# Half of the query projection moved into the attention, and a new order of its first steps

### What is the reference?

```python
qkv = x @ w_qkv                                  # queries, keys, values of all heads
ck = relu(kb.reshape(b, KV, nc, CDIM) @ k_cw1 + k_cb1) @ k_cw2 + k_cb2   # one key per 16 tokens
cv = relu(vb.reshape(b, KV, nc, CDIM) @ v_cw1 + v_cb1) @ v_cw2 + v_cb2
csim = einsum('bhgnd,bhjd->bhgnj', q, ck) * SCALE          # plain queries
c_out = einsum('bhgnj,bhjd->bhgnd', softmax(mask(csim)), cv)
imp = softmax(csim[..., 1:].mean(axis=2))                  # which blocks matter
sel_vals, sel_idx = top_k(imp, 8)
rq, rk = rope(q), rope(k)
fsim = einsum('bhgnd,bhnjd->bhgnj', rq, selected(rk)) * SCALE
ssim = einsum('bhgwid,bhwjd->bhgwij', rq, window(rk)) * SCALE
gates = sigmoid(x @ w_gate + b_gate)
out = gates[0] * c_out + gates[1] * f_out + gates[2] * s_out
x = x + out @ w_out
```

### Which lines change?

- project_a makes only the queries of units 0 to 3 (Q_ORDER 0 and 1), and writes their plain parts first. Those of units 4 to 7 are made in attention_a: matmuls on TensorE, copies and casts on ScalarE, the rotation and the differences on GpSimd, in buffers shared with the probabilities.
- The compressed keys' second matmul gives 48 rows at once (its weights are repeated six times), and the split is written straight into Kc, instead of by six DMAs. Compressed values are written straight into Vc.
- The gates' exponential moves into attention_a, their reciprocal into that of the softmax sums.
- Unit 0's compressed operands are loaded early, its others at the start of attention_a.
- The order of the first steps: comp and imp of unit 0 with its whole selection, then its windows and fine maxima. comp and imp of unit 1 go into round 0, with those of unit 2.
- A_probs has 12 buffers instead of 6, and the ternary weights are cut in place.

The diff, cut:

```diff
@@ project_a, SyncE
+                for i in range(2):
+                    sp.wait_ge(dve.sem, dve.at(0, f"l{i}"))
+                    write_queries(sp, S, i, 0, split[:, i, 0:3], A["s_qp"][0])
+                sp.wait_ge(A["s_qp"][0], 32)
+                load_compressed(sp, I, S, A, 0)
...
-                for row, part in enumerate(K_PARTS):
-                    sp.dma_start(A["Kc"][DA * row:DA * row + DA], cks[:, part]).then_inc(A["s_cmp"], 16)
-                write_queries(3)
-                sp.wait_ge(s_kd, 32)
-                load_unit(sp, I, S, A, 0)
@@ project_a, VectorE
-                nc.vector.tensor_tensor(cks[:, 2].rearrange(flat), ckres[:].rearrange(flat), cks[:, 1].rearrange(flat),
-                                        ALU.subtract).then_inc(dve.sem, 1)
+                nc.vector.scalar_tensor_tensor(out=A["Kc"][0:R_MAX].rearrange(flat), in0=middle, scalar=less[:, 1:2],
+                                               in1=ckres[:].rearrange(flat), op0=ALU.mult, op1=ALU.add).then_inc(dve.sem, 1)
...
-                nc.vector.reciprocal(g, g).then_inc(s_gate, 1)
@@ ring_round
     if r == -2:
-        return compressed
+        return compressed(w) + importance(w)
     if r == -1:
-        out = windows + compressed[:-1] + [(0, "turn bias", v, 0), (0, "turn max1", v, 0)] + compressed[-1:]
+        return turns(v) + windows(v, 0, QT) + fine(v, ())
+    if r == 0:
+        pace = SEL_PACE_SECOND[1:]
+        return (compressed(v) + importance(v) + windows(v, 0, 4, pace[0:4]) + compressed(w, pace[4:8])
+                + windows(v, 4, 5) + turns(v)[:1] + windows(v, 5, QT) + importance(w)
+                + fine(v, SEL_PACE[1:], w)[:3] + turns(v)[1:] + fine(v, SEL_PACE[1:], w)[3:])
@@ attention_a, SyncE
+                load_f(0)
+                comp_mask_rows(sp, I, units[1], s_lc[1])
                 sp.wait_ge(s_clc[1], 1)
                 load_c(1)
                 bias_and_comp_max(0)
+                key_and_place_rows(sp, I, units[1], s_lf[1])
+                load_f(1)
+                for z in range(2):
+                    sp.wait_ge(late_pool.sem, late_pool.at(0, f"low{z}"))
+                    write_queries(sp, S, 2 + z, 0, split[z][:, 0:3], A["s_qp"][1])
+                    sp.wait_ge(late_pool.sem, late_pool.at(0, f"rlow{z}"))
+                    write_queries(sp, S, 2 + z, 3, split[z][:, 3:6], A["s_qr"][1])
                 fine_and_window_max(0)
+                comp_mask_rows(sp, I, units[2], s_lc[2])
+                sp.wait_ge(s_clc[2], 1)
+                load_c(2)
                 bias_and_comp_max(1)
@@ attention_a, TensorE
+                def late_queries(z):
+                    f, n = Q_ORDER[2 + z]
+                    for swap in range(2):
+                        for k in range(2):
+                            last = nc.tensor.matmul(psum[:, SCORE_BANK + 2 * z + swap, :], wq[:, k, swap, P * f:P * f + P],
+                                                    xnT[:, n, k, :], start=(k == 0), stop=(k == 1))
+                        last.then_inc(late_pe.sem, 1)
...
                     if at < 0:
+                        if tag == "turn bias":
+                            late_queries(0)
                         stream(tag, u, i)
+                        if tag == "turn max1":
+                            late_queries(1)
+                            te.wait_ge(A["s_c"], 16 * CONSTANTS)
@@ attention_a, ScalarE
                     if at < 0:
+                        if tag == "turn bias":
+                            late_copies(0)
+                        if tag == "turn max2":
+                            late_copies(1)
+                            late_casts(0)
+                            late_casts(1)
                         between(tag, u, i)
+                sc.wait_ge(late_pool.sem, late_pool.at(0, "rlow1"))
+                sc.wait_ge(A["s_qp"][1], 32)
+                sc.wait_ge(A["s_qr"][1], 32)
@@ attention_a, GpSimd
                     if tag == "imp":
                         select(u)
+                        if u == 0:
+                            late_pool_work(0)
+                            late_pool_work(1)
+                            po.wait_ge(late_pe.sem, late_pe.at(0, "S1"))
+                            po.wait_ge(late_pool.sem, late_pool.at(0, "rlow1"))
+                            clear_comp_rows(nc.gpsimd, units[2], s_clc[2])
+                            clear_other_rows(nc.gpsimd, units[2], s_clr[2])
```

More of the change, by code:

```diff
@@ L120, in sparse_buffers @@
         "Vc": m.sb("A_Vc", [P, UA, VW]),
-        "s_c": sems("a_constants_loaded"),
-        "s_qd": [sems(f"a_queries_written{f}") for f in range(2)],
-        "s_cmp": sems("a_compressed_keys_written"), "s_vc": sems("a_compressed_values_written"),
+        "Q2": m.sb("Q2", [P, 2, GA, N], BF16), "Qc2": m.sb("Qc2", [P, GA, N], BF16),
+        "s_c0": sems("a_first_constants_loaded"), "s_c": sems("a_constants_loaded"),
+        "s_qp": [sems(f"a_plain_queries_written{f}") for f in range(2)],
+        "s_qr": [sems(f"a_roped_queries_written{f}") for f in range(2)],
+        "s_kd": sems("a_keys_written"), "s_vs": sems("a_shifted_values"), "s_mem": sems("a_memory_values_loaded"),
     }
@@ L138, in unit_buffers, with late_operands, write_queries @@
             "K": m.sb(f"K{p}", [P, 3, PAD + N], BF16)}
-UNIT_ROWS = 3
+FIRST_CONSTANTS, CONSTANTS = 3, 5
+def late_operands(A):
+    q = A["Q2"][:].rearrange("p z g t -> p (z g t)").bitcast(F32)
+    w = A["Qc2"][:].rearrange("p g t -> p (g t)").bitcast(F32)
+    return (q[:, 0:4 * GRP].rearrange("p (n k t) -> p n k t", n=2, k=2),
+            q[:, 4 * GRP:8 * GRP].rearrange("p (f t) -> p f t", f=2),
+            w[:, 0:2 * GRP].rearrange("p (k z c) -> p k z c", k=2, z=2))
+def write_queries(sp, S, i, first, parts, sem):
+    f, n = Q_ORDER[i]
+    sp.dma_start(S["qd"][first:first + 3, f * P:f * P + P, GRP * n:GRP * n + GRP].rearrange("s p t -> p s t"),
+                 parts).then_inc(sem, 16)
 def comp_mask_rows(eng, I, U, sem):
@@ L269, in project_a @@
[L269 to L276, removed]
@@ L307, in _ @@
                 load("comp", b2k[:], I["k_cb2"][:])
-                load("comp", b2v[:], rows(I["v_cb2"], 0, [(0, NBLK), (1, DA)]))
+                load("comp", b2v[:], rows(I["v_cb2"], 0, [(0, P), (1, DA)]))
                 load("comp", memk[:], I["mem_ck"][:])
-                load("mem", cv[NBLK - 1:NBLK], I["mem_cv"].rearrange("(o h) d -> o h d", o=1))
+                load("comp", less[:], I["ck_less"][:])
                 for n in range(2):
@@ L330, in _ @@
[L330 to L334, removed]
+                bf = lambda name: I[name].bitcast(BF16)
+                sp.dma_start(A["identb"][:], bf("identb")).then_inc(A["s_c0"], 16)
+                sp.dma_start(A["Kc"][R_MAX:P], bf("kc_rows").unsqueeze(1).broadcast_to([P - R_MAX, UA, NBLK])).then_inc(A["s_c0"], 16)
@@ L364, in _ @@
[L364 to L367, removed]
+                    write_queries(sp, S, i, 3, split[:, i, 3:6], A["s_qr"][0])
+                write_keys(0)
+                write_keys(1)
+                for name, src in (("caus_q", bf("causal_q")), ("caus_k", bf("causal_k")), ("ownb", I["own_bias"])):
+                    sp.dma_start(A[name][:], src).then_inc(A["s_c"], 16)
@@ L369, in _ @@
+                sp.wait_ge(s_cls, 3)
+                for row in (NBLK - 1, P - 1):
+                    sp.dma_start(A["Vc"][row:row + 1, :, 0:DA], I["mem_cv"].rearrange("(o h) d -> o h d", o=1)).then_inc(A["s_mem"], 16)
+                sp.wait_ge(A["s_qr"][0], 32)
+                sp.wait_ge(A["s_kd"], 32)
             @block.tensor
@@ L390, in _ @@
                 te.wait_ge(s_w["proj"], 4 * 16)
[L391 to L399, removed]
+                for i in range(2):
+                    te.wait_ge(act.sem, act.at(0, f"vk{i}1"))
+                    te.wait_ge(dve.sem, dve.at(0, f"g{i}1"))
                     f, n = Q_ORDER[i]
@@ L405, in queries, with keys @@
                         last.then_inc(pe.sem, 1)
[L406 to L410, removed]
+                def keys(n):
+                    for swap in range(2):
+                        for k in range(2):
+                            last = nc.tensor.matmul(bank(K_BANK[n] + swap)[0:64], wk[:, k, swap, :], xnT[:, n, k, :],
+                                                    start=(k == 0), stop=(k == 1))
+                        last.then_inc(pe.sem, 1)
+                keys(0)
                 for kind in range(2):
-                    te.wait_ge(dve.sem, dve.at(0, ("gk", "gv")[kind]))
+                    te.wait_ge(act.sem, act.at(0, ("kvk", "kvv")[kind]))
                     for h in range(HA):
@@ new lines, in key_middle @@
+                def key_middle(n):
+                    sc.wait_ge(dve.sem, dve.at(0, f"ke{n}"))
+                    nc.scalar.copy(ksplit[:, n, 1, :], kres[:, n, :]).then_inc(act.sem, 1)
+                plain_high(0)
+                plain_middle(0)
+                plain_high(1)
```

(119 more changed lines are left out.)

305 lines of the change are left out of this document (143 added, 162 removed).

### What does the profiler show before the change?

The page is one execution under the profiler, slowest core; times in us unless marked ns, Lnnn a source line. Parts: engine busy times, 40 slices in busy tenths (PEclk is TensorE's granted clock), DMA queues, the critical chain, the costliest instruction groups (busy, mean ns, idle before and its releaser), DMA issues. The chain is left out here.

```text
span 860.8 us, 19749 instructions; the slowest of 8 cores (843.7 to 860.8 us)
## 1 busy us (share of the span) xinstructions
PE 683.4 (79%) x6504; PEld 347.3 (40%) x6504; DVE 508.0 (59%) x1143; ACT 382.7 (44%) x712; POOL 108.8 (13%) x215
## 2 busy tenths in 40 slices
PE   3951256798998968989989999977957489998758
PEld 2421132343444424344444443326843244453246
DVE  3675459575776756668767767124454587774032
ACT  1240000354665645556646667762214026666621
POOL 4066400010110200211102110210100000000000
PEclk9975558788999989899989999998988669999979
DMA  8737510601311253013112100008001210300000
GB/s 173 151 112 174 116 50 0 103 23 46 51 41 30 38 146 50 17 46 55 41 25 38 28 3 3 2 3 181 2 0 49 67 37 2 85 2 2 1 0 25
DMA packets 27849, 43.44 MB, mean 50 GB/s; under 512 B 9449, under 2 KB 20041, under 8 KB 25913
## 3 DMA queue, kind: packets, MB, share of 16 engines
q1 hardware_dynamic: 26802, 37.70, 20.1%
q10 hardware_dynamic: 887, 4.46, 2.5%
q0 software_dynamic: 64, 0.03, 0.1%
HBM read 31.70 MB, written 5.77 MB: 44 GB/s over the span
## 5 line engine op out<-in xcount | busy, mean ns | idle before, releaser
L1070 ACT ACTIVATE A_probs<-A_psum 128x512 f32<-128x512 f32 x384 | 222.5, 596 | 168.4 <-PE A_psum L979 96.4
L1152 DVE TENSOR_REDUCE A_max<-A_psum 128x1 f32<-128x512 f32 (+3 forms) x304 | 189.1, 655 | 70.2 <-PE A_psum L909 49.3
L904 PE MATMUL A_psum<-K,Q 128*128 128x512 bf16 (+3 forms) x384 | 112.8, 344 | 21.5 <-issue 10.5
L979 PE MATMUL A_psum<-Q,K 128*128 128x512 bf16 x256 | 100.8, 399 | 0.8
L2210 DVE TENSOR_REDUCE B_max<-B_psum 128x1 f32<-128x512 f32 x128 | 81.0, 686 | 22.4 <-PE B_psum L2058 21.4
L2192 ACT ACTIVATE B_probs<-B_psum 128x512 f32<-128x512 f32 x128 | 72.0, 596 | 43.9 <-PE B_psum L2058 43.0
L1018 PE MATMUL A_psum<-A_probs,Vf 128*32 128x256 f32 x1024 | 85.8, 408 | 0.0
L904 PEld LDWEIGHTS A_psum<-K,Q 128*128 128x128 bf16 x384 | 33.0, 99 | 84.1 <-issue 71.0
L1148 DVE TENSOR_REDUCE A_max<-A_psum 128x4 f32<-128x512 f32 x64 | 43.3, 686 | 24.5 <-PE A_psum L894 24.0
L2058 PE MATMUL B_psum<-B_Kb,B_Q 128*128 128x512 bf16 (+3 forms) x128 | 47.1, 368 | 12.4 <-PEq L1703 10.4
L873 PE MATMUL A_psum<-A_Kc,Qc 128*128 128x64 bf16 x256 | 15.9, 230 | 48.2 <-DMA Qc<-in_zero_rows 27.0
(11 more groups left out here) (279 smaller groups left out, 1086.9 us busy)
## 6 DMA issues: line engine op xcount, KB each, us to landing
Q<-qd SPq DMA_DIRECT2D x42, 128.0 KB
Q<-A_biasT SPq DMA_DIRECT2D x8, 512.0 KB, 4.5
qd<-p_split SPq DMA_DIRECT2D x4, 768.0 KB, 5.0
B_Dk<-in_b_dk SPq DMA_DIRECT2D x8, 384.0 KB
K<-kd SPq DMA_DIRECT2D x42, 48.0 KB
Qc<-qd SPq DMA_DIRECT2D x7, 192.0 KB
X<-in_x SPq DMA_DIRECT2D x4, 256.0 KB, 5.4
rope_q<-in_rope_q SPq DMA_DIRECT2D x1, 1024.0 KB, 14.1
```

The costliest lines, as they stand in the source:

```text
L904: last = nc.tensor.matmul(o[:, g, :], Q[p][:, 0, g0 + g, P * t:P * t + P], K[p][:, 0, PAD + lo:PAD + lo + n], start=(g == 0), stop=True, s ...
L979: last = nc.tensor.matmul(out, K[p][:, 0, PAD + P * kt:PAD + P * kt + P], Q[p][:, 0, 2 * gp:2 * gp + 2, 2 * P * T:2 * P * (T + 1)], start= ...
L1070: nc.scalar.activation(probs[:, k % NP, :], psum[:, SCORE_BANK + k % 2, :], ACT.Exp, scale=SCALE_A).then_inc(s_p, 1)
L1152: op = nc.vector.reduce_max(dst, src[:, 0:ng * n].rearrange("p (g k) -> p g k", g=ng), AX)
```

### How long did it take before?

| | |
|---|---|
| median of 3 runs | 859.3 us (852.37 to 862.42) |
| the profiled execution | 862.37 us, span of its slowest core 860.8 us |
| PE (TensorE) busy | 683.4 us, 79% |
| DVE (VectorE) busy | 508.0 us, 59% |
| ACT (ScalarE) busy | 382.7 us, 44% |
| POOL (GpSimd) busy | 108.8 us, 13% |

### What happened to the run time?

Run time went down by 4.1%.

The median of 9 runs after the change was 828.0 us, beside 858.72 us before. The ratio is 0.9589 with a 95% interval of 0.9514 to 0.9664, so about 35 us less (29 to 42). A second timing of the same kernel, on another occasion, gave 0.9518 (0.9438 to 0.9598). Some executions on 8 cores have a die at a lower clock; ratios, and the ranges of times given further down, leave them out, which is why a ratio and the quotient of two medians can differ.

The account below looks back on a forecast made before the run. The prediction took the first projection, until 76.8 us, and unit 0's maxima waiting for transfers to bound the region of the change. 33 us saved and 9 us given back made 859 - 33 + 9 = 835 us, range 822 to 850.

Parts of the forecast that it names:

- The start of attention A near 60 us, 16 us earlier: End of the first phase: with half the query projection and other work moved out, attention A begins 16 us earlier.
- Another 17 us from the order of the first steps: Before the first probabilities: unit 1's compressed scores and their wait no longer stand between; 17 us, net of late query matmuls.
- 9 us given back in round 0: Round 0 also makes compressed scores and importance for units 1 and 2: 4.5 us TensorE, 14 us VectorE, charged 9 us.
- The strongest way to the other side: Late queries' writes, ahead of unit 0's maxima rows in SyncE's queue, hold first probabilities until about 155 us: about 869 us.
- the first term: First probabilities near 123 us, 33 us earlier, from attention A's earlier start (16 us) and the order of first steps (17 us).
- the second: The 9 us charged for round 0's added compressed scores and importance for units 1 and 2.

Follow-up runs that it names:

- two edits: Changed kernel with units 3 to 7's Q and K loads cut to 64 columns, or their Q transfers paced by waits for probability banks: 0.9570 and 0.9577 of before.

### Why was the prediction right in direction and short in size?

The main cause of the outcome: the first probabilities come 44 us earlier (156.4 to 112.1 us), of which 16.5 us go back in the first unit's stage; units 1 to 7 add a gain of 4 us in one trace and 19.5 us in another. Three parts of the change share the 44 us. The new order of the first steps, alone in the kernel before, moved them to 140.5 us and the time to 0.9806 of before. With the loads of units 1 and 2 issued by SyncE instead of by ScalarE as well, they came at 129.9 us and the time at 0.9609. What is left is mainly the shorter first phase, with which they come at 112.1 us and the time is 0.9589 and 0.9518 in two timings; the intervals of neither separate it from 0.9609. Between two traces in which TensorE never stood still for long without a semaphore, the median core took 822.2 us with the order and the loads alone and 807.0 us with the whole change. That the earlier start is worth its time was shown apart: the changed kernel with attention A held back 15 us took 828.6 to 832.0 us beside 814.4 to 818.0 for the changed kernel itself.

- The start of attention A near 60 us, 16 us earlier: right. It starts at 58.5 us, 18 us earlier, as the phase now ends without half of the queries, the gates' reciprocal, the six copies and unit 0's load; no run shows what each of them gave.
- Another 17 us from the order of the first steps, net of the late matmuls: the term that was mis-sized. It is 44.3 - 18.1 = 26 us. The prediction took 7 to 14 us of late matmuls off it. TensorE does the first half of them while it waits for the block selection: behind these it still waited 8.0 us. With all of them cut to a single pass, from 10.0 to 3.7 us, the first probabilities came 1.2 us earlier, at 110.9 us (2.4 us, counted from the start of attention A). The prediction also left out where the loads are issued, which gave 10.6 us of the 26. Without them in ScalarE's program, in kernels that differ only in where these loads are issued, the exponential of the block scores ran at 86.4 us instead of 95.2 and the selection was made 6.2 us sooner; and the selection rows landed 5.3 us after their issue instead of 11.4.
- 9 us given back in round 0, the stage of the first unit: too low, 16.5 us were measured (61.7 to 78.2 us). Kernels with the new order and the old first phase have the same stage (77.5 and 78.2 us), so that it is the order's price and not that of the late queries. The price may be higher still: in the traced execution of the kernel before TensorE stood still in this stage for 0.9 to 8.7 us, median 6.2, without a semaphore, and the changed kernel with the old order put back, which has no such stop there, took 57.2 us for it. In the changed kernel's stage TensorE waits 4.5 us for the selection rows of unit 1 (A_biasT), and then runs at a granted clock of 0.60 from 142 to 152 us; the busy shares of 92% and 70% that the charge of 9 us went by are of 200 to 300 us, units 0 to 2 of the kernel before, and showed neither.
- Units 1 to 7: left out altogether, and a gain. In the kernel before TensorE waited 14.9 us there for the compressed operands (Qc), and with the windows put first these waits are gone, in the changed kernel and in the kernel before with the new order alone. Their stages took 346.8 us before, 343.0 us in one trace after, in which TensorE twice stood still for 5 us without a semaphore, and 327.3 in another without such stops. With the old order put back they took 346.5 us again.
- The strongest way to the other side, a chain of late queries over ScalarE and GpSimd that holds the first probabilities until 155 us: it did not come. Its writes were all issued by 100 us, 13 us before the maxima rows went out.

So the sum was 859 - 33 + 9 = 835 us, where the measured medians are 828.0 and 814.8 us: 11 us too little on the first term, 7.5 us too little on the second, and a gain of 4 to 19.5 us missed. The first two errors partly cancel, and it is luck, not a right size of either, that the sum lies only 7 us above the first median.

What stays open: why units 1 to 7 have two stops in some executions and none in others, and why the selection rows took 11.4 us to land in one order of the loads. And the shorter first phase was never run alone with a queue that suits the old order: with the old order put back into the changed kernel the time was 1.0146 of before, since TensorE then waited 19 us for unit 2's compressed operands, which SyncE issues only behind unit 0's maxima. That kernel prices the mismatch, not the phase.

### What carries over to other kernels?

Price work that moves onto an engine by what that engine waits for at the new place, not by its duration: cutting 10.0 us of matmuls to 3.7 gave 1.2 to 2.4 us here. Look at what each queue and each engine's program has ahead of the first instruction of a critical chain, DMA issues on a compute engine included. And trace a kernel twice before explaining a difference between two stages: that a stop of 5 us was gone on all cores looked like an effect of two edits, and the same stop was there or not there in one unchanged kernel.

### What did the runs show of the hardware that was not expected?

- TensorE stood still for 3 to 6 us twice, in the stages of units 2 and 5, without a semaphore, in the first trace of the changed kernel and in those of the one with one-pass matmuls, of the new order alone and of the held one; these stages are longer on all 8 cores. In the second trace of the changed kernel it never did. The trace of the kernel before has two as well, in the stages of units 0 (0.9 to 8.7 us) and 3 (2.1 to 5.1 us). In the changed kernel the first stop is from 251.7 to 256.65 us. From 250 to 253 us no instruction block came in on queue q8; one came at 253.1 us, 15.4 us after the block before it, where the gaps on either side of that are 8.5 and 6.6 us. In the kernel before the slowest core's block came at 169.7 us, 17.3 us after the one before it, in a stop from 167.2 to 172.8 us. That the fetch of instructions came late is what the trace shows; that the load of Q and K, issued 10.9 us before, delayed it was not shown. The Trainium skill, "Runtime: NRT & Kernel Launch", Instruction fetch mechanics, says that an engine's sequencer fetches its next 16 KiB block over its own DMA queue while it runs the current one, mostly hidden. The 57 packets with 0.93 MB on q8 agree with the size. That these stops are fetches that were not hidden is how I read the two traces; no run that changed the fetch alone shows it.
- Each stop of the changed kernel cost more than itself: 3.4 to 6.8 us at 1.2 GHz followed, and the stage grew by 6 to 7 us for a stop of 5.
